# The attention score of two sequences as two 64x64 matmuls in place of one 128x128

### What does this kernel compute?

```python
q = jnp.einsum('bnd,hd->bnh', x, Wq)
k = jnp.einsum('bnd,hd->bnh', x, Wk)
v = jnp.einsum('bnd,od->bno', x, Wv)
scores = jnp.einsum('bqh,bkh->bqk', q, k)
attn = jax.nn.softmax(scores, axis=1)
return jnp.einsum('bqk,bko->bqo', attn, v)
```

### Which lines change?

For each tile the two diagonal blocks of the score are computed by a matmul each, with 64 stationary and 64 moving columns; the blocks off the diagonal are no longer written by this step. The semaphore is raised once a group, behind the last matmul, as before.

```diff
                 if name == "pe_score":
                     pe.wait_ge(s_ac, g * 8 + AC["pT"])
-                    group(g, pa3, lambda p: (xnT[:, p, :], pT[:, p, :]))
+                    for p in range(PT):
+                        for b in range(2):
+                            r = slice(b * TP, (b + 1) * TP)
+                            mm = nc.tensor.matmul(pa3[r, p, r], xnT[:, p, r], pT[:, p, r], start=True, stop=True)
+                    mm.then_inc(s_pe, 1)
```

### What did one profiled run look like?

How to read it: one execution, slowest core, us unless ns; L and a number is a source line. 1 busy time by engine, 2 the same in 40 slices (tenths; PEclk the granted TensorE clock), 3 DMA queues, 4 the chain that set the end, 5 groups by cost and what they waited for, 6 DMA issues and landing times.

```text
span 1717.4 us, 30444 instructions
## 1 busy us (share of the span) xinstructions
PE 1691.2 (98%) x7893; PEld 1390.5 (81%) x7893; DVE 1297.6 (76%) x2997; ACT 841.6 (49%) x1478; POOL 982.5 (57%) x1110
## 2 busy tenths in 40 slices
PE   6999999999999999999999999999999999999998
PEld 4888888888878888888888888888888888888887
DVE  8888888888757777777777777777777777777765
ACT  2111111111136566666666566666666666665654
POOL 5666666665425555565655555555555556555555
PEclk9999999999999999999999999999999999999999
DMA  3101000000024545544545554555454554455453
GB/s 97 29 29 29 29 29 29 29 19 10 16 57 106 130 105 126 122 109 108 130 111 118 117 121 104 127 120 116 104 129 111 121 129 106 113 121 119 107 129 79
DMA packets 103703, 156.10 MB, mean 91 GB/s; under 512 B 11044, under 2 KB 100892, under 8 KB 103680
## 3 DMA queue, kind: packets, MB, share of 16 engines
q1 hardware_dynamic: 103680, 155.83, 38.8%
HBM read 145.45 MB, written 10.32 MB: 91 GB/s over the span
## 4 chain that ended last, share of the span: by engine, by line
PE 97%; DVE 2%; issue 0%; DMA 0%; ACT 0%; POOL 0%; POOLq 0%; SPq 0%; DVEq 0%
PE x_ps L1121 7%; PE x_ps L1127 7%; PE x_ps L1131 7%; PE x_ps L1122 7%; PE x_ps L1135 7%; PE y_ps L1161 7%; PE y_ps L1160 7%; PE x_ps L1128 7%; PE y_ps L1163 7%; PE u_ps L977 7%; PE u_ps L979 7%; PE u_ps L978 7%; PE u_ps L999 3%; PE pa L1063 3%; PE ta_ps L986 2%; PE pa L1072 1%
## 5 line engine op out<-in xcount | busy, mean ns | idle before, releaser
L493 POOL TENSOR_TENSOR scaled<-sig,cbb 128x504 f32<-128x504 f32 x512 | 659.0, 1292 | 521.1 <-ACT sig L616 461.2
L916 DVE TENSOR_TENSOR x_ps<-x_ps,scaled 128x504 f32<-128x504 f32 x512 | 351.1, 688 | 265.1 <-POOL scaled L493 262.5
L616 ACT ACTIVATE sig<-x_ps 128x504 f32<-128x504 f32 x544 | 322.6, 593 | 220.6 <-PE x_ps L1131 186.9
L622 ACT ACTIVATE hid_hi<-x_ps 128x504 fp32r<-128x504 f32 x544 | 322.2, 592 | 215.5 <-DVE x_ps L916 205.0
L921 DVE TENSOR_TENSOR hid_lo<-x_ps,hid_hi 128x504 fp32r<-128x504 f32 x544 | 365.7, 672 | 26.5 <-ACT hid_hi L622 24.8
L1121 PE MATMUL x_ps<-x_hi,w_hi 128*128 128x504 f32 x544 | 229.9, 423 | 1.9 <-DVE cbb L951 0.2
L526 ACT ACTIVATE at_hi<-ta_ps 128x512 fp32r<-128x512 f32 x63 | 37.8, 600 | 375.2 <-PE t_ps L988 375.2
L1127 PE MATMUL x_ps<-x_hi,w_hi 128*128 128x504 f32 x544 | 213.1, 392 | 0.0
L1131 PE MATMUL x_ps<-x_lo,w_hi 128*128 128x504 f32 x544 | 212.9, 391 | 0.0
L1122 PE MATMUL x_ps<-x_hi,w_lo 128*128 128x504 f32 x544 | 212.6, 391 | 0.0
L1161 PE MATMUL y_ps<-hid_hi,w_lo 128*128 128x504 f32 x544 | 212.6, 391 | 0.0
(11 more groups left out here) (147 smaller groups left out, 2439.7 us busy)
## 6 DMA issues: line engine op xcount, KB each, us to landing
cbb<-routing_weights SPq DMA_DIRECT2D x254, 504.0 KB, 5.9
chunk<-ffw SPq DMA_DIRECT2D x16, 408.0 KB, 3.2
h_tokens<-h_sb SPq DMA_DIRECT2D x63, 64.0 KB, 1.5
out<-y_sb SPq DMA_DIRECT2D x32, 126.0 KB
h_tok<-h_tokens SPq DMA_DIRECT2D x30, 126.0 KB
routing_weights<-combT SPq DMA_DIRECT2D x32, 63.0 KB, 2.1
ws_raw<-wt SPq DMA_DIRECT2D x2, 512.0 KB, 6.5
ws_more<-wt SPq DMA_DIRECT2D x2, 512.0 KB, 8.6
```

The source lines that it names most:

```text
L493: nc.gpsimd.tensor_tensor(scaled[:, q % 2, :], sig[:, q % 2, :], cbb[:, k % 2, (q - 2) % BATCH, :], ALU.mult).then_inc(s_sc, 1)
L916: nc.vector.tensor_tensor(hid, hid, factor, ALU.mult).then_inc(s_h, 1)
```

### How long did it take before?

| what | value |
|---|---|
| time, median of 3 runs | 1721.08 us (1720.07 to 1721.52) |
| the profiled execution's own time | 1719.18 us |
| its span | 1717.4 us |
| TensorE matmul busy | 1691.2 us, 98% of the span |
| TensorE weight load busy (overlaps) | 1390.5 us, 81% |
| VectorE busy | 1297.6 us, 76% |
| GpSimd busy | 982.5 us, 57% |
| ScalarE busy | 841.6 us, 49% |
| chain that ended last, by engine | TensorE 97%, VectorE 2% |
| granted TensorE clock | full speed in the mean (1.0) |

### Faster or slower?

Run time stayed within half a per cent, down by 0.12%.

| | before | after |
|---|---|---|
| time, median | 1720.01 us (22 runs, 1717.99 to 1721.69) | 1717.88 us (22 runs, 1716.08 to 1719.19) |
| ratio of after to before | | 0.9988, 95% interval 0.9983 to 0.9994 |
| span of the profiled execution | 1717.4 us | 1714.6 us |

The kernel is 2.1 us faster, 0.12%; by the interval the gain lies between 1.0 and 2.9 us. The two profiled spans differ by 2.8 us, but 1.07 us of that is there before the first score instruction starts, so that only the other 1.7 us can belong to the change.

The account below looks back on a forecast made before the run. The prediction took TensorE to bound the kernel; twice the score instructions at half the pitch make 0.89 to 0.96 us a group, adding 0 to 1 us over 16 groups: 1722 us, between 1715 and 1735.

Parts of the forecast that it names:

- TensorE bounds the stretch: Around the score TensorE's instructions stand back to back, so each nanosecond the 64 score matmuls gain or lose reaches the end.
- an instruction's pitch halves: Score matmuls: halving stationary and moving columns takes each instruction from 0.11 us to 0.055 to 0.06 us.
- the load of the stationary columns: Score matmuls: loading 128 stationary columns takes about 0.11 us, about 1 ns a column, so the moving side alone doesn't set the pitch.
- The sum: Score of a group: 16 instructions in place of 8 make 0.89 to 0.96 us; 16 groups add 0 to 1 us.
- a way to a faster end: A tile's two halves load or stream side by side: some 0.5 us a group, about 1715 us; chance of faster 0.18.
- The way to a slower end: Score loads don't shrink with columns: 16 instructions at 0.11 us, 14 us more, 1735 us; chance of slower 0.37.
- The other slow way: Hand-over between score instructions doesn't shrink with columns: 0.11 us each, 1.78 us a group, 1735 us; chance of slower 0.37.

### Why the prediction missed the gain

The change makes the kernel 2.1 us faster (ratio 0.9988, 0.9983 to 0.9994). A group's score is that of four tiles, with two sequences in each. The main cause is that the two 64-column matmuls of a tile run side by side in the two column halves of TensorE's array, which saves 0.42 us in a group; a hand-over between full-width and half-width matmuls takes 0.345 us of it back. The prediction was 1722 us, no difference that counts. Of the 4.1 us between that and the measured 1717.88 us, 1.1 us lie in its starting point: the 3 runs that it started from had a median of 1721.08 us, the 22 runs beside the change 1720.01.

- **TensorE bounds the stretch, and each nanosecond of the score goes into the end.** Right. In the loop a group's stretch around the score, from the last wide matmul (504 moving columns) ahead of it to the second one behind it, went from 1.341 to 1.263 us, 0.078 us less in 15 groups; the first group, ahead of the loop, lost 0.28 us there. Together that is 1.45 us. The trace after is 1.7 us shorter from the first score instruction to the end; of the rest, 0.18 us lie in the later steps of the first group. The measured interval, 1.0 to 2.9 us, holds both sums.
- **With half the columns on both sides an instruction's pitch halves, from 0.11 us to between 0.055 and 0.06.** Right, and of its reason, the load of the stationary columns, the runs bear out that the stationary side holds the pitch. With the order changed so that neighbours use the same array columns, the 64-column instructions started singly every 58 ns. With 128 stationary and 64 moving columns the pitch stayed at 0.11 us and the kernel took 1733.66 us: the stationary columns have to shrink with the moving ones. At 64 moving columns an instruction starts every 58.3 ns with 64 stationary columns, every 110.0 ns with 126 (the router's matmuls) and every 111.7 ns with 128, which is 0.83 ns for each stationary column. The Trainium skill, page "TensorE: Matmul & The Clock Gate", section "LDWEIGHTS (loading the stationary operand)", lets the time of a load go with its columns. The trace agrees in these pitches, and in the score's own loads, 138 ns for 64 columns and 192 for 128; the shown length of a load is a weaker sign, as the transposes' loads of 128 columns show 140 ns. That it is the load itself that holds the pitch, and nothing else that goes with the stationary columns, is not shown.
- **The sum: 16 such instructions one behind the other, 0.89 to 0.96 us a group, a change of 0 to 1 us.** This is the step that failed, by two terms of opposite sign. First, the instructions do not follow each other singly. They start in pairs 6 to 7 ns apart, one in each half of the columns, and a pair takes the 58 ns of one: 0.46 us a group in place of some 0.93. The prediction named this only as a way to a faster end, at some 0.5 us a group and 1715 us. That it is the columns that matter was shown by issuing the same matmuls with all four first sequences ahead of the four second ones: the instructions started singly except for a few in the middle, and the kernel took 1722.79 us, 2.8 us more than before and so some 4.9 us more than the change. The Trainium skill, page "TensorEngine Tiling (Array Packing)", section "Key Properties", says that different tiles of the array can load and multiply in parallel. The pairs agree with it.
- **The second missing term is the hand-over.** The sum had none. The first 64-column load does not start along with the wide matmul ahead, as the 128-column load did: 0.54 us lie between it and the load ahead of it, in place of 0.24. So the score starts 0.313 us behind that wide matmul, where the pitch of the wide ones is 0.228; the first pair takes 0.107 us in place of 0.058; and from the last pair to the second wide matmul behind the score there are 0.494 us, where a pair and a wide pitch make 0.286. Together this is the 0.345 us a group, to a few nanoseconds. Issuing the score in two parts, with two hand-overs a group, cost 0.36 us more a group and brought the kernel to 1722.66 us; the same split of the full-width score cost nothing (1719.60 us beside 1719.99). The same section of "TensorEngine Tiling (Array Packing)" in the Trainium skill says that a change of the tiling mode drains TensorE. The late first load and the 0.36 us of the second hand-over agree with that. How far the engine runs empty is not shown: the first 64-column load starts 0.07 us ahead of the shown end of the wide matmul, and the ends of matmuls are modelled.
- **The way to a slower end: 16 instructions at 0.11 us, 1735 us.** It did not happen with the change, but it is what the moving side alone gives (1733.66 us). The other slow way, a hand-over between any two instructions that does not shrink, did not show, as 64-column instructions followed each other singly every 58 ns. The hand-over that there is stands at the change of width, as a price for a group and not for each instruction; the pairs outweighed it by 0.08 us.

So 8 x 0.058 + 0.345 = 0.81 us stand where 0.89 us stood before and the prediction had 0.89 to 0.96.

### What carries over to other kernels?

Where a matmul's result is wanted only in diagonal blocks of 64, two matmuls with 64 stationary columns that write different halves of the output partitions can share the time of one; issue them alternately, one half and then the other, since the same matmuls sorted by half lost all of the gain here (1722.79 us, beside 1719.99 before). Count the hand-overs: going from full-width matmuls to these and back cost 0.345 us, as much as some six and a half pairs save (0.111 us of a full-width FP32 instruction less 0.058 us of the pair, 0.053 us each), so by that sum such matmuls should stand together in long runs. Halving the moving columns alone, with twice as many instructions, cost 13.7 us: with 128 stationary columns an instruction took 0.11 us either way.

### What did the hardware show beyond that?

- An FP32 instruction of this kernel with 128 stationary columns keeps TensorE for 0.11 us with 128 moving columns and with 64 alike. At 64 stationary and 64 moving columns it is 58 ns.
- With the matmuls sorted by half, 11 of a group's 16 instructions had started after 457 ns, where single starts every 58 ns from the second on would allow 8. The 16 starts fall into two series of eight with the same steps, 106 to 107 ns once and then 58 to 59: from 0 ns (0, 107, 165, 223, 282, 340, 398, 457) and from 288 ns (288, 394, 453, 511, 569, 628, 686, 744). Only the first instruction of each series is shown 270 ns long, the others 222. The simplest reading is that a series is a half, and that three matmul instructions of the first half, ahead in the program, started behind the first of the second half. The trace doesn't say which instruction wrote which half, so this is inferred from the starts and lengths alone.
